# Recurrent attention and table FFN on one core: one x buffer for the next group's statistics, one for the output, and the statistics moved into the down stage

## The diff under test

`x_sb` becomes two buffers with fixed roles: `x_next` for the statistics and the xhat tiles of the group to come, and `x_out`, into which the present group's x is loaded a second time for the output addition. The load of `x_next` for the group after the next moves into the down stage (after the ninth down block), and its statistics stand on VectorE between the product of C12 and the addition of C22 of the down stage, with the power for `rstd` on GpSimd between two of its output additions. The second group's statistics are taken in the setup. The first two xhat tiles stand between the copies of queries and keys, their high copies on ScalarE likewise, and the high and low copies of the sums made of them stand earlier. Scores, retrieval, probabilities and two transposes of x move by some places in the order of the products, two blend transposes come earlier in the down stage, and around the last set the high copies, low halves and the copies of the hidden sums change order.

```diff
@@ -217,7 +217,8 @@
         wo_hi = sb("wo_hi", [P, V], F16)
         wo_lo = sb("wo_lo", [P, V], F16)
         ring = sb("ring", [P, 2, NP, 2, BANK], F16)
-        x_sb = sb("x_sb", [P, 2, GT, V], F32)
+        x_next = sb("x_next", [P, GT, V], F32)
+        x_out = sb("x_out", [P, GT, V], F32)
         xp = sb("xp", [P, 2, V], F32)
         xhat_half = sb("xhat_half", [P, GT, 2, V], F16)
         xt = sb("xt", [P, 2, 2 * KC, GRP], F16)
@@ -477,20 +479,20 @@
-        SCORES = {3: 0, 12: 1, 24: 2, 34: 3}
-        RETRIEVE = {7: 0, 17: 1, 29: 2}
-        PROBS = {4: 0, 13: 1, 25: 2}
-        LOWPR = {5: 0, 14: 1, 26: 2}
+        SCORES = {2: 0, 12: 1, 24: 2, 34: 3}
+        RETRIEVE = {6: 0, 17: 1, 29: 2}
+        PROBS = {3: 0, 13: 1, 25: 2}
+        LOWPR = {4: 0, 14: 1, 26: 2}
         MIX = {11: 0, 20: 1}
         UPDATE = {9: 0, 18: 1, 30: 2}
         ROWS1 = {16: 0, 27: 1}
         ROWS2 = {17: 0, 27: 1}
         BLEND = {20: 0, 30: 1}
         EXP, GATES = 0, 4
-        XHAT = {1: 0, 3: 1}
-        XPOSE = {8: 0, 10: 1}
-        XSUMHI = {3: 0}
-        XSUMLO = {5: 0}
+        XHAT = {0: 0, 1: 1}
+        XHIGH = {1: 0, 2: 1}
+        XSUMHI = {0: 0}
+        XPOSE = {4: 0, 6: 1}
         PARTS = ((0, CK), (CK, CV), (CV, CGT), (CGT, QKV))
         NSM = 6
@@ -508,6 +510,7 @@
         XHAT_AT = {13: 0, 14: 1, 16: 2, 17: 3}
         XLOW_AT = {14: 0, 15: 1, 17: 2, 18: 3}
         X_AT = 7
+        X2_AT, NORM2_AT = 26, 30
         WEIGHTS_AT = {12: 0, 13: 1, 14: 2, 15: 3}
         FREE = 1
@@ -612,7 +615,10 @@
                 if b < NU:
                     load_codes(b)
                 if b == X_AT:
-                    load_x(0, row_group(0, 0))
+                    load_x(row_group(0, 0))
+                if b == X2_AT:
+                    sp.wait_ge(s_xh, GT)
+                    load_x(row_group(0, 1))
                 if b in WEIGHTS_AT:
                     load_weights(WEIGHTS_AT[b])
                 for s, op in WRITES.get(b, ()):
@@ -630,14 +636,12 @@
                     c = min(2, ND - 2 * k)
                     sp.dma_start(to[:, 0:c], dblocks[e, k, :, 0:c]).then_inc(done, 16)
-            def group(i, g, last):
+            def group(i, g, last, ahead):
                 gi = i * GPB + g
-                if not last:
-                    nxt = row_group(i + (g + 1) // GPB, (g + 1) % GPB)
-                    for t in DOWN:
-                        sp.wait_ge(s_y[t], 16 * (gi + FREE))
-                        sp.sem_inc(s_go, 1)
-                        sp.dma_start(x_sb[:, 1 - g, t], x_v[nxt][:, t]).then_inc(s_x[1 - g], 16)
+                for t in DOWN:
+                    sp.wait_ge(s_y[t], 16 * (gi + FREE))
+                    sp.sem_inc(s_go, 1)
+                    sp.dma_start(x_out[:, t], x_v[row_group(i, g)][:, t]).then_inc(s_xo, 16)
                 sp.wait_ge(s_qkl, gi * (1 + NH) + 1 + NH)
                 for s, half in enumerate((qk_hi, qk_lo)):
@@ -672,15 +676,19 @@
                         load_block((n + RING) % NSEQ, ring_slot(g, n))
                     if m == 0 and not last:
                         turn_sums(0)
-                    if m == 6 and not last:
-                        for j in (2, 3):
-                            transpose_x(1 - g, j, gi * GT + GT + j + 1)
-                    if m == 9:
+                    if m == 6:
                         blend(2)
-                    if m == 13:
+                        if not last:
+                            for j in (2, 3):
+                                transpose_x(1 - g, j, gi * GT + GT + j + 1)
+                    if m == 8 and ahead:
+                        sp.wait_ge(s_xh, gi * GT + 2 * GT)
+                        sp.sem_inc(s_go, 1)
+                        load_x(row_group(i + 1, g))
+                    if m == 10:
                         blend(3)
-                        if not last:
-                            turn_sums(1)
+                    if m == 13 and not last:
+                        turn_sums(1)
                 for t, n in ((3, 2), (2, 2), (1, 4), (0, 4)):
                     store(t, n)
@@ -776,16 +784,14 @@
             pool.wait_ge(s_row, 32)
             pool.dma_start(mask[:, :, :],
                            bass.AP(fade_rows, P, [[2 * P * NH - 1, P], [2 * P, NH], [1, P]])).then_inc(s_mask, 16)
+            pool.wait_ge(s_var, 4)
+            G_.tensor_tensor(rstd[:, :], var[:, :], nhalf[:, :], ALU.pow).then_inc(s_rstd, 1)
             def heads(ap):
                 return ap.rearrange("p (h c) -> p h c", h=NH)
-            def group(i, g, last):
+            def group(i, g, last, ahead):
                 gi = i * GPB + g
-
-                if not last:
-                    pool.wait_ge(s_var, 2 * gi + 4)
-                    G_.tensor_tensor(rstd[:, :], var[:, :], nhalf[:, :], ALU.pow).then_inc(s_rstd, 1)
                 def low1(s):
                     pool.wait_ge(s_hh1, gi * NSET + s + 1)
@@ -837,7 +843,9 @@
                 def finish(n):
                     block, t0, v0 = ((C11, 2, 0), (C12, 2, HV), (C22, 0, HV), (C21, 0, 0))[n]
-                    to = x_sb[:, g, t0:t0 + 2, v0:v0 + HV]
+                    to = x_out[:, t0:t0 + 2, v0:v0 + HV]
+                    if n == 0:
+                        pool.wait_ge(s_xo, 16 * GT * (gi + 1))
                     pool.wait_ge(s_y1, gi * GT + n + 1 + GT)
                     G_.tensor_tensor(to, to, block, ALU.add).then_inc(s_yr, 1)
@@ -868,6 +876,7 @@
                     x_low(0)
                     x_low(1)
                     x_sums(0)
+                    x_sums_low(0)
                 for n in range(NPG):
                     s, p = n // NP, n % NP
                     if p == 0 and s >= 2:
@@ -880,11 +889,9 @@
                         h_sums2(s - 1)
                     if n in LOWPR:
                         fade(LOWPR[n])
-                    if n in XSUMLO and not last:
-                        x_sums_low(XSUMLO[n])
                 low2(ND)
+                low1(ND)
                 h_sums_low(ND - 1)
-                low1(ND)
                 fade(GT - 1)
                 if not last:
                     x_low(2)
@@ -893,14 +900,18 @@
                 finish(0)
                 if not last:
                     x_sums_low(1)
-                for n in range(1, GT):
-                    finish(n)
+                finish(1)
+                if ahead:
+                    pool.wait_ge(s_var, 2 * gi + 6)
+                    G_.tensor_tensor(rstd[:, :], var[:, :], nhalf[:, :], ALU.pow).then_inc(s_rstd, 1)
+                finish(2)
+                finish(3)
             with pool.Fori(0, NB - 1) as i:
                 for g in range(GPB):
-                    group(i, g, False)
+                    group(i, g, False, True)
             for g in range(GPB):
-                group(NB - 1, g, g == GPB - 1)
+                group(NB - 1, g, g == GPB - 1, False)
         @block.scalar
@@ -1012,6 +1023,13 @@
                         act.wait_ge(s_y1, gi * GT - 2 + GT)
                         copy(q32[:, :], B[0][:, :], scale=2.0 ** QP).then_inc(s_q32, 1)
                     copy(qk_hi[:, j], B[j % 2][:, :], scale=2.0 ** QP).then_inc(s_qk, 1)
+                    if j in XHIGH and not last:
+                        act.wait_ge(s_dwr[ND - 1], 16)
+                        x_high(XHIGH[j], gi * GT + GT + XHIGH[j] + 1)
+
+                def x_sums_high(pair):
+                    act.wait_ge(s_tt, (gi * 2 + 3 + pair) * NTT)
+                    copy(chalf[:, pair, 0], tt[:, :, :].rearrange("p c v -> p (c v)")).then_inc(s_th, 1)
                 for t in range(GT):
                     act.wait_ge(s_pv, gi * GT + t + 1)
@@ -1019,9 +1037,8 @@
                     copy(logit[:, t], B[VB[t]][:, HD:HD + NH], scale=f_down[:, 3:4]).then_inc(s_lg, 1)
                     act.wait_ge(s_vb, gi * GT + t + 1)
                     copy(vb_hi[:, t], vb32[:, :]).then_inc(s_vbh, 1)
-                    if t in XHAT and not last:
-                        act.wait_ge(s_dwr[ND - 1], 16)
-                        x_high(XHAT[t], gi * GT + GT + XHAT[t] + 1)
+                    if t in XSUMHI and not last:
+                        x_sums_high(XSUMHI[t])
                 def pair(bank, s):
                     M, w = FM[MS[s][0]], len(MS[s])
@@ -1084,8 +1097,6 @@
                     s, p = n // NP, n % NP
                     if p == 0:
                         first_copy(s)
-                        if s >= 2:
-                            h_sums_high(s - 2)
                         if s:
                             high1(s - 1)
                     if p == 1 and 0 < s < ND:
@@ -1096,18 +1107,17 @@
                             high2(s - 1)
                     if p == 5:
                         silu2(s)
-                        if s == ND:
+                        if 0 < s < ND:
                             h_sums_high(s - 1)
                     if n == EXP:
                         act.wait_ge(s_sm, gi * NSM + 2)
```

(56 more changed lines are left out.)

## The program it belongs to

```python
xn = layernorm(x)                                   # (8, 1024, 512)
q, gate = xn @ Wq, softmax(xn @ Wg)                 # D = 128, three heads
for i in range(3):
    k, v = xn @ Wk[i], xn @ Wv[i]
    w = sigmoid(decay_logits[i]) ** max(t - s - 1, 0) * (t > s)
    blended += gate[..., i:i+1] * ((q @ k.T * w) @ v)
s = blended @ Wo * out_scale
g = silu((silu(xn @ lut[gate_idx].T) * (xn @ lut[up_idx].T)) @ lut[down_idx].T)   # inner width 1376
out = x + s * g
```

## Where the time went without the edit

| what | before |
|---|---|
| device time, median of 3 | 1972.12 us (1968.11 to 1973.28) |
| the profiled execution | 1968.46 us, span 1966.6 us |
| PE busy | 1824.8 us (93%) |
| VectorE (DVE) busy | 1346.3 us (68%) |
| ScalarE (ACT) busy | 811.4 us (41%) |
| GpSimd (POOL) busy | 1032.9 us (53%) |
| DMA packets | 354.53 MB, mean 180 GB/s |
| granted PE clock of the core | 0.992 |

### Profiler output for the unedited kernel

One profiled execution on the slowest core, in us unless ns is written; L12 is line 12 of the kernel. 1 busy time (PEld: TensorE's weight loads), 2 busy tenths in 40 slices (PEclk: granted clock), 3 DMA queues, 4 the chain that ended last, 5 costly groups with the idle time before them and its releaser, 6 DMA issues.

```text
span 1966.6 us, 45132 instructions
## 1 busy us (share of the span) xinstructions
PE 1824.8 (93%) x15944; PEld 1414.2 (72%) x15944; DVE 1346.3 (68%) x2629; ACT 811.4 (41%) x1407; POOL 1032.9 (53%) x1041
## 2 busy tenths in 40 slices
PE   6899999899998999999998999999999999999997
PEld 2337868687776868677686867868686786869686
DVE  7867758475775858577584857758575775858584
ACT  3773433343443344343433434433343444444342
POOL 9204737275473736457373745637364563737453
PEclk9999999999999999999999999999999999999999
DMA  9966666758575675866667585766758676676753
GB/s 224 340 242 159 179 178 178 184 140 230 147 181 162 184 183 153 214 152 179 180 168 182 152 219 150 185 163 176 188 156 210 152 194 166 163 196 163 186 148 105
DMA packets 401849, 354.53 MB, mean 180 GB/s; under 512 B 221553, under 2 KB 277617, under 8 KB 401537
## 3 DMA queue, kind: packets, MB, share of 16 engines
q1 hardware_dynamic: 390608, 344.57, 64.8%
q0 software_dynamic: 11008, 6.89, 2.4%
HBM read 277.56 MB, written 35.52 MB: 159 GB/s over the span
## 4 chain that ended last, share of the span: by engine, by line
issue 40%; POOL 29%; PE 19%; DVE 4%; DMA 3%; ACT 2%; SPq 1%; POOLq 1%; ACTq 0%; DVEq 0%
PE F L1898 9%; POOL region L826 5%; PE F L1859 4%; POOL region L806 4%; POOL hs L812 3%; POOL hs L818 3%; POOL hs L820 3%; DMA region<-mixed_half 2%; DVE region L1432 2%; POOL hs L822 2%; POOL xhat_half L847 2%; POOL faded L834 2%; PE B L1739 1%; ACT region L912 1%; POOL x_sb L842 1%
## 5 line engine op out<-in xcount | busy, mean ns | idle before, releaser
L1859 PE MATMUL F<-xtc,ring 128*128 128x256 f16 (+1 forms) x4224 | 495.1, 273 | 0.0
L1859 PEld LDWEIGHTS F<-xtc,ring 128*128 128x128 f16 (+1 forms) x4224 | 416.0, 100 | 42.5
L1859 PE MATMUL F<-xt,ring 128*128 128x256 f16 (+1 forms) x3168 | 388.4, 276 | 44.8 <-ACT region L1046 31.3
L1898 PE MATMUL F<-ring,region 128*128 128x256 f16 x3360 | 385.3, 273 | 4.4 <-POOL region L806 4.4
L1859 PEld LDWEIGHTS F<-xt,ring 128*128 128x128 f16 (+1 forms) x3168 | 310.0, 101 | 94.1 <-issue 18.3
L1898 PEld LDWEIGHTS F<-ring,region 128*128 128x128 f16 x3360 | 326.7, 98 | 56.3 <-POOL region L806 7.9
L826 POOL TENSOR_TENSOR region<-hs,region 128x1024 f16<-128x1024 f32 x80 | 181.4, 2268 | 180.5 <-ACT region L912 180.5
L912 ACT ACTIVATE region<-region 128x512 f16<-128x512 f32 (+3 forms) x256 | 128.2, 507 | 283.5 <-DVE region L1529 174.8
L842 POOL TENSOR_TENSOR x_sb<-x_sb,region 128x512 f32<-128x512 f32 x64 | 81.0, 1265 | 172.9 <-DVE region L1593 172.9
L1529 DVE SCALAR_TENSOR_TENSOR region<-region,scale_hf 128x512 f32<-128x512 f32 x96 | 169.4, 1765 | 0.6
L912 ACT ACTIVATE region<-F 128x512 f32<-128x512 f32 (+2 forms) x168 | 95.8, 572 | 165.2 <-PE F L1859 82.6
(11 more groups left out here) (269 smaller groups left out, 3332.2 us busy)
## 6 DMA issues: line engine op xcount, KB each, us to landing
ring<-blocks SPq DMA_DIRECT2D x546, 256.0 KB, 3.1
ring<-dblocks SPq DMA_DIRECT2D x224, 256.0 KB, 3.2
x_sb<-in_x SPq DMA_DIRECT2D x64, 256.0 KB, 3.4
out_y<-x_sb SPq DMA_DIRECT2D x64, 256.0 KB, 3.4
ring<-blocks SPq DMA_DIRECT2D x112, 128.0 KB, 2.5
ring<-dblocks SPq DMA_DIRECT2D x112, 128.0 KB, 2.8
blocks<-ring SPq DMA_DIRECT2D x35, 256.0 KB, 7.5
x_sb<-codes SPq DMA_DIRECT2D x10, 512.0 KB, 8.6
```

What stands on the lines that cost most here:

```text
L1859: ins = T_.matmul(out_, a, b, start=fresh, stop=False, skip_group_check=True)
L1898: ins = T_.matmul(bank[:, j * HV:(j + 1) * HV], a, b, start=fresh, stop=False, skip_group_check=True)
```

## Timing with the edit

The edit saved 5.6% of the run time.

| what | before | after |
|---|---|---|
| device time, median | 1972.7 us (4 runs) | 1860.49 us (4 runs, 1856.78 to 1868.55) |
| ratio | | 0.9437 (95% interval 0.94 to 0.9475), 112 us faster |
| span of the profiled execution | 1966.6 us | 1854.7 us |
| PE busy, same 15,944 matmuls | 1824.8 us | 1796.2 us |
| VectorE busy | 1346.3 us | 1295.9 us |

What follows compares the result with a forecast made beforehand. TensorE was taken as the engine everything waits on, idling at group starts and ends. Four fifths of 74 us of waits would go, the setup gain 3 us: 1972 - 59 + 3 = 1916 us, range 1890 to 1946.

Steps and rivals of the forecast that it cites:

- the queue of VectorE's work ahead of the values' copies: At each group's start: four statistics and two xhat tiles among the values' copies delay TensorE's first scores and fifth product.
- the sums' copy in front of the SiLU's table load: ScalarE at the group's start: the sums' high copy precedes the SiLU table load; the second set's first product waits for that SiLU.
- the late x: At the group's start VectorE waits for the next group's x before the values' copies that TensorE's first scores need.
- the waits at the last retrieval and the last chunk: At the group's end: retrieval waits for the low probabilities, the last chunk for GpSimd's low half; both among the five waits.
- VectorE's and GpSimd's work stays the same: Reason given for the unrecovered fifth of the waits: with the same work on these engines, it reappears as other waits.
- a gap of 4.35 us: VectorE's idle time in the down stage before the addition at 1048.07 us, to hold about 3.2 us of statistics.
- five waits: TensorE's waits at group start and end: 64.3 us in 1400 us, 5.0 us a group, 74 us over 15 groups.
- The fifth taken off: Of the 74 us of TensorE waits, four fifths, 59 us, were expected to go; the rest to reappear as other waits.
- The 3 us for the second statistics in the setup: The setup was expected to gain one set of statistics, adding some 3 us to the time.
- The way to the other side: Late x loads among the down blocks hold back statistics, additions and products: some 5 us lost a group, about 1990 us; slower 0.06.

## Looking back

### Why the prediction was right in its direction and wrong in its size

It said faster, 1916 us (1890 to 1946); the kernel took 1860.5 us, 112 us less than before where 56 were forecast.

**The main cause.** TensorE stopped standing still between groups of matmuls, because the helper engines' copies that it waited for are ready earlier: beyond the usual start-to-start distances it lost 140.9 us before and 29.2 us after, and that is the 112 us. Two kernels between the one before and the changed one divide it in three steps. With two buffers, the early x load and the blend transposes ahead of it, but all else as before, the kernel took 1980.9 us, 8 us more than before. With the statistics in the down stage, the two tiles among the queries' and keys' copies and the new orders of scores and sums as well, it took 1911.5 us: 69 us less. With the orders of ScalarE, GpSimd and VectorE around the last set as well, which is the full change, it took 1860.5 us: 51 us less. So the buffers pay nothing alone; they let the statistics and the two tiles come earlier.

**Which step at the head.** The prediction held that the queue of VectorE's work ahead of the values' copies was the cause, together with the sums' copy in front of the SiLU's table load. What counts most is when the two tiles are made. With only the tiles put back among the values' copies, on a kernel with the old orders of scores and sums, the time rose from 1863.0 to 1915.2 us: tile, high copy, low half, sums, sums' high copy, table load, SiLU is one chain, it then ended too late, and the gap at the SiLU was 37.2 us where it had been nothing. The orders of the sums' copy and of the scores together were worth at most 3 us, and the four statistics run once more among the values' copies, with the tiles early, cost 7 us. That leaves, as an estimate, 15 us for moving the statistics: 69 us for the whole step, less 52 for the tiles and 3 for the orders. The gaps bear it out, and here the prediction was right about VectorE's queue: ahead of the fifth product TensorE lost 14.2 us with statistics and tiles among the values' copies and x early, and nothing with the tiles alone there. The early x by itself left that gap as it was (14.6 us before). That the first scores waited for the late x was right: with x early that gap fell from 15.3 to about 3 us.

**The last set.** The prediction named the waits at the last retrieval and the last chunk and expected them to go; they went (18.9 and 13.6 us of gaps, and 7.1 us inside the down products that it did not price). With the engines' orders put back alone the kernel took 1911.5 us, 51 us more than with them. The prediction also held that VectorE's and GpSimd's work stays the same. The instructions do, but with the old orders VectorE's product of two hidden halves took 1719 ns in the mean and with the new ones 1141: GpSimd worked beside it in 64 of 80 cases with the old orders and in 48 with the new. That is 55 us of VectorE's time. How much of it is in the 51 us is not shown; no wait of TensorE is for that line.

**The move into the down stage.** It was forecast to fit in a gap of 4.35 us. It does: in the group read, the statistics end 0.39 us before the addition behind them could start, and in the tightest two of 14 groups they end just as it could; TensorE waits for it in none.

**The step that failed is the price of the waits.** The sum was 74 us, less a fifth, plus 3 us, so 56 us. The same five waits (for the SiLU, ahead of the last retrieval, the fifth product, the first last-chunk product and the first scores) are 96.1 us by matmul distances. Part of the shortfall, 8.5 us, is scaling: the list of the whole span has 82.5 us for them (31.3 + 16.4 + 11.8 + 11.0 + 12.0). About half of that is that the stretch read, 500 to 1900 us, was divided by 13 groups where it holds 12.3 (1400 us at about 114 us a group); the rest is that two of the waits come in all 16 groups, and that the wait for the first scores is not alike from group to group. What is left, 13.6 us, is what the list cannot show: it counts idle from the modelled end of a matmul, 0.27 us after its start, while the next of that shape may start 0.11 us after it, so each wait costs 0.16 us more than it reads, and a shorter one is not listed at all. That, with the half-clock stretches, is also why "busy" fell by 28.6 us with the same matmuls. The Trainium skill, Perfetto Trace Analysis, section Identifying the Most-Contended Engine, says that matmul busy share is no good measure of how close a kernel is to its limit, since matmuls are pipelined; this trace agrees: the same 15,944 matmuls show 1824.8 us busy before and 1796.2 us after, and the span less the busy time fell by 83 us where the span fell by 112.

The fifth taken off (15 us) was for waits that would come back elsewhere. None of the five did; 12.8 us came in another place, at the matmuls of queries, keys and values, most of it ahead of the keys'. Half-clock stretches, which the prediction left out, were worth 8.4 us. The 3 us for the second statistics in the setup did not show: the first group's queries start at 139.6 us in place of 139.7 us. Put together: 56 forecast, + 15 for the fifth, + 3 for the setup, + 8.5 scaling, + 13.6 tails, + 8.4 clock, + 7.1 down products, + 6.1 output projections, + 6.8 small gaps, - 12.8 keys = 111.7 us.

**The way to the other side.** The prediction feared that the x loads among the down blocks would come late and hold the statistics back. They did not, but the loads hold back what is queued behind them: with the two blend transposes at their old places, behind the loads, the full change took 1904.4 us, 44 us more (63 us of gaps and half clock, less 17 us that the matmuls of queries, keys and values then did not lose), and the early x alone on the kernel before took 2032.8 us, 60 us slower than before. The collision was real, on the transpose and not on x, and the change avoids it by two lines that the prediction did not price.

**Open.** After the change TensorE still loses 18.7 us at the queries, keys and values, most of it in six waits of 1.6 to 3.0 us ahead of a keys' product, one in every second group. There VectorE starts the first low copy late, 3.65 us after the high copy that it reads has ended on ScalarE, though nothing that the profile shows holds it:

```profile
1427.67 0.69 DVE L1466 SCALAR_TENSOR_TENSOR region<-B,region 128x512 f16<-128x512 f32 x1 [5.90 <-issue]
```

It is where the loop over sequences turns. The loss goes with the order of transposes and x loads: in all kernels with the blend transposes ahead of the loads these matmuls lost 16.5 to 21.5 us, in all three with the transposes behind them 2.1 to 4.2 us, and 5.9 us in the kernel before, which has no such loads. Why is open. A cure for it would be worth some 15 us, an estimate from these differences. Nor was it tried whether the last set's orders pay on the kernel before without the new buffers, and the 15 us for the statistics was worked out and not measured by a run that moves them alone.

### What to carry to other kernels

Trace each short wait of the bottleneck engine back through the chain of helpers to the first link that could start earlier; here that was two tiles of 0.54 us each, whose chain runs over three engines to the SiLU, and moving them with their high copies gave 52 us. Price such waits by matmul start-to-start distances and not by the listed idle. A share taken off for waits that might come back was too much here, where the whole chain behind each wait was moved. When a load is made earlier in a shared queue, look first at what small, urgent transfer stands behind it, and put that one ahead.

### What the runs showed of the hardware

**The clock falls at some gaps of 2 to 3 us.** In the kernel before five stretches at half clock (granted 0.5, that is 1.2 GHz for 2.4) begin at gaps of 2.3 to 3.4 us, and in ten other groups a gap of 2.3 to 2.5 us left the clock up; after the change gaps of up to 3.0 us did too. The matmul behind one such gap, and from PE's windows of the kernel before (us from and to, length, busy, granted clock, DMA share, GB/s) the gap and what followed:

```profile
1078.97 0.22 PE L1744 MATMUL B<-region 128*128 128x128 f16 x1 [3.44 <-DVE region L1468]
```

```profile
1076.00:1079.00 3.00, 0.03 (x1) 1.00 0.45 129
1079.10:1082.50 3.40, 2.90 (x19) 0.50 0.00 0
```

In runs with more idle these stretches were 13 (24.0 us lost), 15 (29.3 us) and 22 (38.3 us). So such a wait can cost a good deal more than its own length: with the blend transposes put back there were 24.0 us of half-clock loss beside 47.0 us of gaps at the output projection.

**Table loads.** The load of ScalarE's function table took 1.28 us each time, and in the kernel with the tiles moved back it began 0.02 us after the copy ahead of it ended (1054.45 + 1.06 to 1055.53 us). The Trainium skill, ScalarE: Activation LUTs, section What ACT_TABLE_LOAD costs, gives about 1283 ns for the load, which this trace shares, and about 1380 ns for a drain beside it, of which nothing shows between these rows; the measurement decides here, and from the end of the copy to the start of the SiLU it is 1.32 us (1055.51 to 1056.83 us).

**VectorE beside GpSimd.** VectorE's product of two hidden halves (128x512, float32) took 0.75 us in each of the 32 cases after the change in which GpSimd was idle beside it, and 1.36 us in the mean in the other 48. Before, GpSimd worked beside it in 77 of 80 cases: it took 1.97 us in the mean in 46 of them and 2.5 us in 16. One of the latter, with GpSimd's rows of the same time:

```profile
1101.28 2.54 DVE L1529 SCALAR_TENSOR_TENSOR region<-region,scale_hf 128x512 f32<-128x512 f32 x1
```

```profile
1101.15 2.12 POOL L826 TENSOR_TENSOR region<-hs,region 128x1024 f16<-128x1024 f32 x1 [4.29 <-ACT region L912]
1103.23 1.27 POOL L834 TENSOR_TENSOR faded<-state,fade_tile 128x384 f32<-128x384 f32 x1
```
